# Routing chain ahead of the mixing, with the division on ScalarE, in a fused convolution and expert-bias kernel

**Trace summary.** The page is one execution under the profiler, slowest core; times in us unless marked ns, Lnnn a source line. Parts: engine busy times, 40 slices in busy tenths (PEclk is TensorE's granted clock), DMA queues, the critical chain, the costliest instruction groups (busy, mean ns, idle before and its releaser), DMA issues.

```text
span 664.5 us, 11006 instructions
## 1 busy us (share of the span) xinstructions
PE 588.4 (89%) x3675; PEld 496.6 (75%) x3675; DVE 546.5 (82%) x971; ACT 186.9 (28%) x364; POOL 258.5 (39%) x148
## 2 busy tenths in 40 slices
PE   0689989989999899998999899998999989999996
PEld 0577778767887677787777778777788867888884
DVE  7795888987788897887898887889778889887775
ACT  4123322224122332214222232222521243222110
POOL 2260238223472317432373332831356322233224
PEclk9898999989999899998999999998999989999998
DMA  5468768879787779877788977887988778898853
GB/s 203 125 234 293 260 227 289 324 292 344 274 288 279 286 287 339 314 289 270 258 320 301 342 286 251 292 296 294 328 305 297 278 263 305 311 341 285 313 194 129
DMA packets 69513, 186.15 MB, mean 280 GB/s; under 512 B 8692, under 2 KB 40436, under 8 KB 57332
## 3 DMA queue, kind: packets, MB, share of 16 engines
q1 hardware_dynamic: 69492, 185.89, 77.7%
HBM read 151.14 MB, written 34.73 MB: 280 GB/s over the span
## 4 chain that ended last, share of the span: by engine, by line
PE 45%; DVE 27%; issue 13%; DMA 7%; ACT 3%; POOL 1%; SPq 1%; DVEq 1%; ACTq 0%
PE y L1064 20%; PE bank_t L1109 9%; PE y L1075 8%; DMA out_dram<-zs 5%; DVE weight L833 5%; PE bias_p L1152 2%; DVE zs L856 2%; PE bias_p L1154 2%; DVE dropped L819 2%; DVE zs L783 2%; DVE token L806 2%; DVE zs L798 2%; PE bank_s L1139 1%; DVE zs L789 1%; DVE top L814 1%
## 5 line engine op out<-in xcount | busy, mean ns | idle before, releaser
L367 POOL TENSOR_TENSOR zs<-zs,xs 128x1024 f32<-128x1024 f32 x62 | 149.1, 2405 | 365.7 <-DVE zs L856 355.3
L1064 PE MATMUL y<-u_hi,toe 128*128 128x512 f32 (+3 forms) x768 | 209.8, 348 | 3.4 <-DMA toe<-filters 2.1
L1064 PEld LDWEIGHTS y<-u_hi,toe 128*128 128x128 f32 x768 | 135.7, 190 | 16.9 <-DMA toe<-filters 3.3
L1064 PE MATMUL y<-u_lo,toe 128*128 128x512 f32 (+3 forms) x384 | 132.9, 355 | 0.0
L1075 PE MATMUL y<-u_hi,toe_g 128*128 128x512 f32 x480 | 119.2, 321 | 0.0
L798 DVE TENSOR_TENSOR zs<-y,mask 128x512 f32<-128x512 f32 x68 | 46.8, 690 | 67.5 <-PE y L1064 66.1
L1075 PEld LDWEIGHTS y<-u_hi,toe_g 128*128 128x128 f32 x480 | 85.6, 188 | 7.7
L1109 PE MATMUL bank_t<-zs,rwt 128*64 128x256 f32 x496 | 68.5, 423 | 19.4 <-DVE weight_t L840 17.2
L1064 PEld LDWEIGHTS y<-u_lo,toe 128*128 128x128 f32 x384 | 72.8, 190 | 8.0
L770 DVE TENSOR_TENSOR u_lo<-us,u_hi 128x2048 fp32r<-128x2048 f32 x32 | 78.6, 2457 | 0.0
L1075 PE MATMUL y<-u_lo,toe_g 128*128 128x512 f32 x240 | 77.4, 322 | 0.0
(11 more groups left out here) (154 smaller groups left out, 774.0 us busy)
## 6 DMA issues: line engine op xcount, KB each, us to landing
us<-in_x_rev SPq DMA_DIRECT2D x32, 1024.0 KB, 12.4
toe_g<-filters SPq DMA_DIRECT2D x32, 1024.0 KB, 8.9
xs<-in_x SPq DMA_DIRECT2D x32, 1024.0 KB, 12.9
toe<-filters SPq DMA_DIRECT2D x31, 1024.0 KB, 5.4
out_dram<-zs SPq DMA_DIRECT2D x31, 1024.0 KB, 10.8
toe_f<-filters SPq DMA_DIRECT2D x60, 256.0 KB, 6.5
filters<-k_parts SPq DMA_DIRECT2D x32, 34.0 KB
out_dram<-zs SPq DMA_DIRECT2D x2, 512.0 KB, 2.9
```

The costliest lines, as they stand in the source:

```text
L367: nc.gpsimd.tensor_tensor(zs[k % 4][:, cs, :, :], zs[k % 4][:, cs, :, :], xs[k % 2][:, cs, :, :], ALU.add).then_inc(final, 1)
L1064: ins = nc.tensor.matmul(y[j][:, lo:hi, :], tiles[k % 2][:, part, d * P:(d + 1) * P], u[:, lo - d:hi - d, j, :], start=(n == 0), stop=(n = ...
```

**Timings so far.**

| quantity | before |
| --- | --- |
| time, median of 3 | 666.83 us |
| time of the profiled execution | 666.35 us |
| its span | 664.5 us |
| granted TensorE clock, mean | 0.977 |
| TensorE matmul busy | 588.4 us, 89% |
| VectorE busy | 546.5 us, 82% |
| GpSimd busy | 258.5 us, 39% |
| ScalarE busy | 186.9 us, 28% |
| DMA engines, share of the large queue | 77.7%, mean 280 GB/s |

**Task.**

```python
K = 2.0 * einsum('hn,hnl->hl', Ct, exp(P)).real          # one filter of 1024 taps per channel
y = irfft(rfft(u, n=2*L) * rfft(K, n=2*L))[..., :L]      # causal convolution
y = (y + u * D[:, None]) * mask[:, None, :]
logits = einsum('th,eh->te', flat, router_weight) + router_bias    # flat = y as (T, 1024)
scores = softmax(logits, axis=-1)
topk_w, topk_idx = top_k(scores, 8)
w_dense = zeros((T, E)).at[arange(T)[:, None], topk_idx].add(topk_w)
out = x + flat * topk_w.sum(-1, keepdims=True) + einsum('te,eh->th', w_dense, expert_bias)
```

**Modification.** Six things change. On TensorE the transposes of the logits (`tokens`) come ahead of `middle` and the second half of channel 0. On VectorE the logit sum, the selection and `weigh` come ahead of the mixing of half 0, and `weigh` no longer divides. On ScalarE a new function `scale_weights` divides, as a copy with a scale for each partition, and the copy of the middle term comes behind the exponentials. The tables of the next four groups are made by ScalarE at the second group of four instead of the third. Three of the phase reductions on VectorE come earlier in their group. GpSimd waits for VectorE's low part of the next group before it starts its phases, and for VectorE's tables before it goes on in the third group of four.

```diff
@@ gpsimd, group
                 if k == 0 and there(g + UNROLL):
+
+                    pool.wait_ge(u_lo_ready, g + 2)
                     phases(it + 1)
+                if k == 2 and there(g + UNROLL - k):
+
+                    pool.wait_ge(tab_dve, STEPS * it + 2 * STEPS)
                 if there(g - 2):
                     residual(g - 2, it, k - 2, 0)
@@ scalar
+            def scale_weights(g):
+
+                act.wait_ge(kept_step, 2 * g + 2)
+                if not (isinstance(g, int) and g == 0):
+                    act.wait_ge(weight_mm, g)
+                for j in range(2):
+                    ins = nc.scalar.activation(weight2[:, j, :, :], kept[:, j, :].unsqueeze(1).broadcast_to([P, 2, E]),
+                                               ACT.Copy, scale=rsum[:, j:j + 1])
+                ins.then_inc(weights_ready, 1)
@@ scalar, group
-                if paired(g):
-                    copy_middle(g)
-                if k == 2 and there(g + UNROLL - k):
-                    tables(it + 1)
                 if there(g - 1):
...
                     ins.then_inc(exp_done, 1)
+                if paired(g):
+                    copy_middle(g)
+                if there(g - 1):
+                    scale_weights(g - 1)
+                if k == 1 and there(g + UNROLL - k):
+                    tables(it + 1)
                 if paired(g + 1):
                     split_pairs(g + 1)
@@ vector, weigh
+                if not (isinstance(g, int) and g == 0):
+
+                    dve.wait_ge(weights_ready, g)
                 dve.wait_ge(exp_done, g + 1)
                 nc.vector.reciprocal(rsum[:, :], esum[:, :]).then_inc(kept_step, 1)
...
-                dve.wait_ge(kept_step, 2 * g + 2)
-                if not (isinstance(g, int) and g == 0):
-                    dve.wait_ge(weight_mm, g)
-                nc.vector.tensor_tensor(weight2[:, :, :, :], kept[:, :, :].unsqueeze(2).broadcast_to([P, 2, 2, E]),
-                                        rsum[:, :].unsqueeze(2).unsqueeze(3).broadcast_to([P, 2, 2, E]), ALU.mult)\
-                  .then_inc(weights_ready, 1)
@@ vector, last_weigh
+                if j == 0:
+                    dve.wait_ge(weights_ready, G - 1)
@@ vector, group
+                if tables_next and k == 1:
+                    reduce_phases(it + 1, 0, HB, *steady, steps=(2, 3, 4))
+                if there(g - 1):
+                    add_logits(g - 1)
+                    top(g - 1)
                 if there(g - 2):
                     scale(g - 2, k - 2, 0)
+                if there(g - 1):
+                    weigh(g - 1)
+                if there(g - 2):
                     mix(g - 2, k - 2, 0)
                     scale(g - 2, k - 2, 1)
                 if tables_next and k == 2:
                     make_tables(it + 1, 0, HB, *steady)
                 masked(g, it, k, 0, 1)
-                if there(g - 1):
-                    add_logits(g - 1)
-                    top(g - 1)
                 if there(g - 2):
                     mix(g - 2, k - 2, 1)
-                if there(g - 1):
-                    weigh(g - 1)
...
-                if tables_next and k == 1:
-                    reduce_phases(it + 1, 0, HB, *steady, steps=(2, 3, 4))
@@ tensor, group
                     bias(g - 2, 0)
+                if there(g - 1):
+                    tokens(g - 1)
                 if paired(g):
                     middle(g, it, k)
                 convolve(g, it, k, 0, 1)
-                if there(g - 1):
-                    tokens(g - 1)
```

**Predicted.** The prediction took TensorE to bound the kernel, idling mostly for VectorE. From 666.8 us it took 44 for two waits and 5 for the clock, and added 11 for new waits: about 629 us, range 612 to 649.

**After the run.** Change in run time: -4.8%.

The changed kernel takes 634.10 us (median of 4 runs, 633.38 to 635.60), the kernel before on the same chips 666.54 (664.04 to 668.11): a ratio of 0.952, interval 0.9484 to 0.9555. The forecast was 629 us, 612 to 649.

What follows compares the result with a forecast made beforehand.

Steps and rivals of the forecast that it cites:

- The cause: VectorE's division starts just after GpSimd's residual; about 2.1 us of its 2.50 is waiting for GpSimd, delaying the masking behind it.
- The two waits of TensorE: TensorE's idling for VectorE, 26.7 us ahead of the weights' transpose and 17.2 ahead of the logits, nearly goes: minus 44 us.
- The new waits: Waits from later mixing, tables meeting the residual and later GpSimd phases: 0.3 to 0.4 us on 30 groups, plus 11.
- The bias buffer: Mixing half 0 ends some 2 us later, near TensorE's need for this buffer; part of the plus 11 us.
- the phases: GpSimd's phases start later and push residual and pairs to the group's end; part of the plus 11 us.
- tables would meet the residual: Tables on VectorE may meet the residual on GpSimd; part of the plus 11 us.
- The clock: Clock falls lose about 1.7 us each, 12 us for seven if every fourth group has one; less than half counted, minus 5.
- A period near 17.6 us a group: Aim for the length of each group, given 16.82 to 16.89 us of TensorE's work in it.
- The DMA engines did have to go faster: For the aimed period, DMA at a share of 0.82 has to go faster as well.
- The way to the other side: Late GpSimd phases block VectorE 2 us in every group, loads late behind: 670 us; slower by over 0.3% had chance 0.06.

**Why the prediction was right, and which terms of it were not.**

**The cause was named rightly.** The main cause of the 32.4 us is that VectorE's division by the sum of the exponentials no longer stands behind GpSimd's residual. In the kernel before it took 2.36 us on average, and where the residual ran beside it, it ended within 0.3 us of the residual's end. With one wait added to the kernel before, which keeps GpSimd from starting first, and nothing else changed, it took 0.42 us and the kernel 638.45 us instead of 666.37. With only the division moved to ScalarE the kernel took 632.87 us, the whole of the gain. With the whole change made but the division back on VectorE it took 633.21. Holding GpSimd back, moving the division to another engine and moving it to a quiet place are three ways to take away the same collision.

The Trainium skill ("SBUF — State Buffer", section "Who interferes with whom") states that a VectorE instruction with two inputs in SBUF and a GpSimd instruction that reads SBUF exclude each other, and that whoever starts first makes the other wait for its whole length. The traces agree: the division took 2.50 us beside the residual and 0.42 alone, so it waited 2.1 us, while `scale`, which has one input in PSUM, took 1.21 us on average both in the 30 cases with the residual beside it and in the 32 without. `mix`, with one input in PSUM too, took 1.21 us in both cases in the changed kernel.

**The two waits of TensorE.** The prediction let nearly all of two waits of TensorE go, 44 us: the one ahead of the transpose of the mixing weights, and the one ahead of the logits for `weight_t`, the low part of those weights. The first went wholly (26.7 to 0), the second by two thirds (17.2 to 6.1): minus 37.8. The second had little to do with the division: with only the division moved to ScalarE it was still 16.2 us. The 6 us that are left lie where GpSimd's phases run: there VectorE's rounding of the phases took 2.67 us instead of 0.56, the last masking of the group came late, and TensorE waited 1.0 us ahead of the logits.

**The new waits, put at 11 us.** Mis-sized: by the waits that the trace names they are about 20. The largest was not foreseen. With the groups shorter, the first masking of a group met the store of four groups earlier still on its way: VectorE waited 38.3 us for stores, and TensorE 13.8 us for the filter's low part that is made behind it. The 3.0 us ahead of the same sum for which the profile names no releaser ("issue"), 2.7 for the bias buffer and 1.1 more for tiles make 20.6. With less traffic, most of the load of x left out of the changed kernel, VectorE waited 1.8 us for stores and TensorE was idle for 0.1 us ahead of the shared sum, so these two waits do come from the transfers. The bias buffer had been named, as had the phases; that tables would meet the residual did not come true, as GpSimd waits for them.

**The clock, put at 5 us.** Mis-sized the other way. The prediction reckoned with seven falls of the clock in the kernel before, 1.7 us lost by each, 12 us together, and then counted less than half of it without a reason. Between 60 and 620 us of its span the kernel before has six, one in every fourth group, and each costs as much (0.91 granted over 18.75 us, 1.7 us), about 10 us; in the changed kernel every stretch between 60 and 606 us is at 1.00. The mean granted clock gives the same: 0.023 of 664.5 us was lost before and 0.008 of 631.1 after, 15.3 and 5.0 us. TensorE's busy time fell by 14.3 us for the same 3,675 matmuls, so by this estimate about 10 of the 14 are clock. Where the other 4 come from is not shown; with only the residual held back the busy time fell by 9.5 us (588.4 to 578.9) at a mean clock of 0.978 instead of 0.977, so it is no measure of the clock alone.

Each of the six falls follows a wait of 1.76 to 1.81 us ahead of the logits, the longest waits for `weight_t`, and a wait of 0.67 us ahead of the weights stands some 3 us in front of it. The timeline's line of one of them, and the window of the logits behind it (length, busy of PE, PEld, DVE, ACT, POOL, clock, DMA share, GB/s):

```profile
301.87 0.44 PE L1109 MATMUL bank_t<-zs,rwt 128*64 128x256 f32 x2 [1.81 <-DVE weight_t L840]
```

```profile
301.87:305.02 3.15, 3.15 (x17) 1.83 (x17) 3.12 (x4) 0.00 (x0) 0.00 (x0) 0.59 0.33 133
```

0.59 granted lies between the two levels, 1.2 and 2.4 GHz, so the window holds a stretch at the lower one. Such a wait does not always bring a fall. With only the division moved to ScalarE six waits of 1.79 to 1.80 us stand at the same place, the 0.67 us in front of them are gone, and the clock fell behind three of them. The stretches around two of the six, one with a fall and one without:

```profile
208.00:215.00 7.00, 5.20 (x28) 3.32 (x27) 6.60 (x9) 1.67 (x2) 0.00 (x0) 0.76 0.91 374
282.00:289.00 7.00, 5.20 (x40) 4.16 (x38) 6.87 (x9) 1.11 (x2) 0.00 (x0) 1.00 0.86 346
```

The longest waits ahead of the weights, of 1.49 and 2.48 us, which have no such wait for `weight_t` near them, had no fall behind them. The changed kernel has no gap over 1.63 us between 60 and 620 us, and no fall there: less waiting gave time back twice. How much each of the two waits had to do with the falls is not separated.

**So the sum came out by luck in part:** waits were forecast at -33 and measured at -19.1 (the idle time of the profiled executions), the clock at -5 and the busy time measured at -14.3. The first error is 13.9 us one way, the second 9.3 us the other way, and they cancel for the most part.

A period near 17.6 us a group was the aim; of the four groups measured two last 17.7 and 18.0 us and two 19.0 and 19.1. The aim rested on a reading that was too low: 16.82 to 16.89 us of TensorE's work in a group, from two stretches of the kernel before that hold 99 and 109 matmuls. A group has 115 on average (3,675 in 32 groups), and the four groups after, with 113 to 116, have 17.36 to 17.74 us of work. So 17.6 us would have left TensorE next to no idle time. The DMA engines did have to go faster, from 294 to 308 GB/s in the stretch from 60 to 620 us, at a share of 0.85 instead of 0.81.

**What the other moves are worth.** The forecast did not price the new order (all of the change but the division) apart from the division. At full traffic it is worth nothing: 634.10 us with it, 632.87 without it. With 26.6 MB of traffic less (most of the load of x left out) the kernel with the new order took 610.84 us and the one without it 625.00: it is worth 14 us as long as the transfers keep up. At full traffic the changed kernel gives this back in waiting for stores; the lighter traffic gave it 23.3 us and the other kernel 7.9. The chain of work that ended last says the same: transfers have 48% of it in the changed kernel, against 7% in the kernel before, and 4% in the changed kernel with the light load. Letting the stores go ahead of the filter write and the loads did not bring it back: the small filter write landed later (the DMA list waited 209.9 us for it instead of 86.3), TensorE waited 23.8 us for tiles instead of 3.2, and the kernel took 640.85 us. Not tried was more room, a fifth buffer for the masked results, and which transfer, if made smaller or moved, frees the rest; so whether the bytes or only their order limit the kernel now stays open.

**The way to the other side** (GpSimd's phases late, so that VectorE is blocked in several instructions of every group, 670 us) happens in one group of four and not in every one: VectorE's mask-and-multiply of the scores averages 0.58 us against 0.27, its rounding of the phases 1.54 against 0.63, over the kernel 9.4 and 12.7 us of VectorE. What the trace names of it at TensorE is the 6.1 us of waiting for `weight_t`.

**What to carry to other kernels.**

Compare the time of an instruction with that of a similar one by elements: a VectorE instruction on two SBUF inputs that takes as long as GpSimd's neighbour and ends with it is probably waiting, and that part of its busy time is no work; let GpSimd start behind it, or put it where GpSimd is quiet, before rebuilding anything. Before adding up what a list of moves should bring, look at the resource that everything shares: here the transfers took back all that the moves beside the first had won. In one DMA list, look first at the small transfer that others wait for: here a store put ahead of it cost 6.8 us, though VectorE no longer waited for the store.

**What the runs showed of the hardware that was not expected.**

- A tiny instruction of VectorE was held up as well: the negation of 128x2 maxima, 0.17 us in other groups, took 0.94 in the group with the phases, and ended with GpSimd's instruction that had started 0.56 us ahead of it.
- The transfer that waits for a write of 34 KB was issued 4.0 us after the write behind loads, and 8.7 us after it behind a store of 1,024 KB issued 3.5 us ahead, on DMA engines at a share of about 0.85.
- A gap of 1.81 us in TensorE's work was followed by 3.15 us at a granted clock of 0.59, and six gaps of 1.76 to 1.81 us in one kernel by six falls (each with another gap of 0.67 us some 3 us in front). With the division moved alone three of six such gaps had no fall behind them, and in the kernel before a gap of 2.48 us ahead of the transpose of the weights had none either.
